# A two-pass adjacency kernel on one core: 32x32 blocks turned in place in eighteen resident slots, with products over four chunks

**Profiler page.** The page is one execution under the profiler, slowest core; times in us unless marked ns, Lnnn a source line. Parts: engine busy times, 40 slices in busy tenths (PEclk is TensorE's granted clock), DMA queues, the critical chain, the costliest instruction groups (busy, mean ns, idle before and its releaser), DMA issues.

```text
span 642.3 us, 15855 instructions
## 1 busy us (share of the span) xinstructions
PE 605.3 (94%) x7310; PEld 292.2 (46%) x7310; DVE 317.0 (49%) x347; ACT 138.9 (22%) x208; POOL 106.7 (17%) x126
## 2 busy tenths in 40 slices
PE   6899999999999999999999998999999999978774
PEld 4435545554554555455554566554443434313112
DVE  2577877757576876747586673212040402203004
ACT  2003260603305060421506054111000101001001
POOL 3055250401305050220505031100000000000000
PEclk9999999999999999999999999899999999999998
DMA  8998869595977959596895807999999999999992
GB/s 231 374 368 320 310 225 366 183 367 184 380 272 280 358 178 367 188 362 241 282 364 178 295 3 274 391 403 392 402 410 413 409 413 409 411 412 410 413 398 79
DMA packets 93221, 204.10 MB, mean 318 GB/s; under 512 B 14780, under 2 KB 14820, under 8 KB 93156
## 3 DMA queue, kind: packets, MB, share of 16 engines
q1 hardware_dynamic: 87556, 201.72, 84.1%
q10 hardware_dynamic: 5600, 1.38, 1.0%
HBM read 201.78 MB, written 1.31 MB: 316 GB/s over the span
## 4 chain that ended last, share of the span: by engine, by line
PE 80%; DMA 13%; DVE 3%; SPq 2%; ACT 1%; issue 1%; ACTq 0%
PE psum L755 34%; PE psum L852 22%; PE psum L940 12%; DMA slot<-in_adj_dram 6%; PE psum L860 5%; DMA cut_last<-in_adj_dram 3%; DMA cut<-in_adj_dram 3%; PE psum L796 2%; DVE cut L597 1%; DMA X<-in_x_dram 1%; PE psum L960 1%; PE psum L809 1%; PE psum L922 1%; PE psum L910 1%; SPq L253 1%; SPq L256 1%
## 5 line engine op out<-in xcount | busy, mean ns | idle before, releaser
L597 DVE STREAM_TRANSPOSE cut<-slot 128x2048 f32<-128x2048 f32 x80 | 177.8, 2280 | 62.6 <-PE psum L852 62.3
L755 PE MATMUL psum<-slot,E 128*64 128x512 f32 x888 | 201.7, 596 | 1.2 <-DMA slot<-in_adj_dram 0.8
L852 PE MATMUL psum<-cut,T 32*64 32x256 f32 x5120 | 147.9, 377 | 1.4 <-DVE cut L597 1.2
L852 PEld LDWEIGHTS psum<-cut,T 32*64 32x64 f32 x5120 | 115.1, 131 | 47.5 <-issue 30.2
L372 POOL COPY turned<-cut_last 32x1024 f32<-32x1024 f32 x80 | 82.7, 1034 | 252.7 <-PE psum L860 241.5
L755 PEld LDWEIGHTS psum<-slot,E 128*64 128x64 f32 x888 | 60.9, 137 | 123.2 <-issue 115.5
L415 ACT ACTIVATE turned<-cut_last 32x1024 f32<-32x1024 f32 x80 | 84.4, 1055 | 17.0 <-DVE cut_last L597 10.2
L406 ACT ACTIVATE T<-T 32x256 f32<-32x256 f32 x60 | 24.8, 414 | 239.1 <-DVE T L575 237.9
L698 DVE TENSOR_TENSOR T<-psum,dinv 128x256 f32<-128x256 f32 x10 | 4.2, 425 | 144.6 <-PE psum L960 144.2
L940 PE MATMUL psum<-slot,E 128*64 128x512 f32 x272 | 64.6, 596 | 6.2 <-DMA slot<-in_adj_dram 6.2
L940 PE MATMUL psum<-cut,E 128*64 128x512 f32 x224 | 53.4, 597 | 4.0 <-DMA cut<-in_adj_dram 4.0
(11 more groups left out here) (111 smaller groups left out, 295.5 us busy)
## 6 DMA issues: line engine op xcount, KB each, us to landing
slot<-in_adj_dram SPq DMA_DIRECT2D x136, 1024.0 KB, 8.7
cut<-in_adj_dram SPq DMA_DIRECT2D x35, 1024.0 KB, 17.3
cut_last<-in_adj_dram SPq DMA_DIRECT2D x10, 1024.0 KB, 13.5
turned<-in_adj_dram SPq DMA_DIRECT2D x10, 1024.0 KB, 17.5
X<-in_x_dram SPq DMA_DIRECT2D x5, 256.0 KB, 8.7
out_dram<-T ACTq DMA_DIRECT2D x10, 128.0 KB, 9.9
T<-in_L_gnn_W_u_dram ACTq DMA_DIRECT2D x2, 16.0 KB, 2.9
T<-in_L_gnn_W_i_dram ACTq DMA_DIRECT2D x2, 16.0 KB, 3.1
```

The costliest lines, as they stand in the source:

```text
L597: v.transpose(to.rearrange("p c (j k r) -> p j k c r", j=JB, r=Q32), slot[c % NS][:, :, :].rearrange("p k (j c r) -> p j k c r", j=JB, r=Q ...
L755: return mm(acc[half[b % 2], :], E[:, b, :], view[:, b % CB, :], start=(b < 2), stop=(b >= NB - 2))
L852: last = mm(acc[half[h], a, u * 2 * P:(u + 1) * 2 * P], T[step % 2][rows_a, jb, (c - a) % 4, :], cut[u][rows_a, c, h, :, jb * P:(jb + 1) * P],
```

**Starting point.**

| what | before |
|---|---|
| median time of three runs | 643.8 us |
| profiled execution: time, span | 644.01 us, 642.3 us |
| busy, share of the span: TensorE, its weight loads | 94%, 46% |
| VectorE, ScalarE, GpSimd | 49%, 22%, 17% |
| read from HBM | 201.78 MB, 316 GB/s over the span |
| chain that ended last: TensorE, transfers | 80%, 13% |

**Reference program.**

```python
# layer 0 (u for the first 2048 rows, i for the rest)
u = par_u[0] * par_u[1] * (diag_u[:, None] * x[:2048] @ W_u) + x[:2048]
i = par_i[0] * par_i[1] * (diag_i[:, None] * x[2048:] @ W_i) + x[2048:]
e = concatenate([u, i])
h = adj @ (adj.T @ e)
y = (h - mean(h)) * rsqrt(var(h) + 1e-5) * gamma + beta + x
x1 = layernorm(x + y)
# layer 1
dinv = rsqrt(adj.sum(axis=0) + 1.0)
z = dinv[:, None] * (x1 @ W)
o = relu(dinv[:, None] * (adj.T @ z + z) + b)
out = layernorm(x1 + o)
```

**Change tried.**

- The rows of `adj`, `x` and the output are grouped in fours: partition p of chunk q holds rows 512q + 4p to 512q + 4p + 3, in place of rows p of four blocks of 128. The column sums (degrees) and scales are brought into that order by small matmuls.
- All five loads of `x` are issued ahead of the first chunk.
- Two strips of eight slots and two last slots take the place of nine slots and the `cut` buffers. VectorE turns the 32x32 blocks in place, once TensorE has summed the chunk. The chunk's slot is free for the strip after next when the strip's products are done.
- A product of h takes 32 rows by 512 columns: one row block of four chunks.
- There are two rounds a strip. From strip 1 on each half of the products comes ahead of the half of the next strip's sums.
- The first eight chunks of the last strip are turned back, and both strips of the first pair are then swept from their slots. Twelve chunks of that pair are loaded again: eight of strip 0 as soon as the products of the strip before the last are done, and chunks 8 and 9 of both strips.
- The last strip's products over chunks 8 and 9 stand ahead of the first sweep of the second pass.

```diff
-NS = 9
-UNITS = 2
-UQ = 4
-SPARE = NB // CB * RES - NS
-T_ROUNDS = 4
+NF = 8
+T_ROUNDS = 2
...
-FIRST_CUTS = ([0, 1, 2, 3, 4, 5], [6, 7, 8, 9])
-CUTS = ([0, 1, 2, 3, 8, 9], [4, 5, 6, 7])
 WARM = 4
-LATE = 6
+
+FIRST = [(0, 0), (0, 1), (0, 2), (0, 3), (1, 0), (1, 1), (1, 2), (1, 3), (0, 4), (0, 5), (1, 4), (1, 5),
+         (0, 6), (0, 7), (1, 6), (1, 7), (0, 8), (1, 8), (0, 9), (1, 9)]
+FIRST_LOADS = [(s, q) for s, q in FIRST if s == 0 or q >= NF]
...
+    x_rows = x.rearrange("(q p k) f -> p q (k f)", p=P, k=CB)
+    out_rows = out.rearrange("(q p k) f -> p q (k f)", p=P, k=CB)
+    adj_rows = adj.rearrange("(q p k) j -> p q k j", p=P, k=CB)
...
-        slot = [sb(f"slot{i}", [P, CB, JW]) for i in range(NS)]
-        cut = [sb(f"cut{i}", [P, 4, 2, 2, JW]) for i in range(UNITS)]
-        cut_last = sb("cut_last", [P, 4, 2, JW])
-        turned = sb("turned", [P, 4, 2, JW])
+        slot = [sb(f"slot{i}", [P, NF, CB, JW]) for i in range(2)]
+        last_slot = sb("last_slot", [P, NQ - NF, CB, JW])
+        turned = sb("turned", [P, 4, NQ - NF, CB, JB, Q32])
...
-            return slot[(step * NQ + q) % NS]
-
...
+            return slot[step % 2][:, q] if q < NF else last_slot[:, q - NF]
+
+        def chunk_loaded(step, q):
+
+            return (slot_loaded[step % 2][q], step // 2 + 1) if q < NF else (last_loaded[q - NF], step + 1)
...
+        def place(m):
+
+            s, q = FIRST[m]
+            if q < NF:
+                return slot[s][:, q], slot_loaded[s][q], NJ // 2
+            if q == NF:
+                return last_slot[:, s], last_loaded[s], NJ
+            return turned[:, :, :, :, :, :].rearrange("p a h k j r -> p (a h k j r)")\
+                [:, s * CB * JW:(s + 1) * CB * JW].rearrange("p (k j) -> p k j", j=JW), turned_loaded[s], 0
+
...
-            load_x(1)
+            for g in range(1, NG):
+                load_x(g)
             for c in range(NJ * NQ):
-                if c >= NS:
-                    n = c - NS
-                    if n % NQ == NQ - 1:
-                        sp.wait_ge(t_done, n // NQ + 1)
-                    else:
-                        sp.wait_ge(chunk_summed, n // NQ * (NQ - 1) + n % NQ + 1)
-                    sp.wait_ge(chunk_cut, cuts_by(n))
-                load(slot[c % NS][:, :, :], slot_loaded[c % NS], c % NQ, (c // NQ + RES) % NJ)
-                if c + 2 < NG:
-                    load_x(c + 2)
-                if c == NS - 1:
+                step, q = c // NQ, c % NQ
+                if q < NF and step >= 2:
+                    sp.wait_ge(slots_used, step - 1)
+                elif q >= NF and step >= 1:
+                    sp.wait_ge(moved_act, step * len(ACT_MOVES))
+                    sp.wait_ge(moved_pool, step * len(POOL_MOVES))
+                load(chunk(step, q), chunk_loaded(step, q)[0], q, (step + RES) % NJ)
...
+            for s, q in FIRST_LOADS:
+                m = FIRST.index((s, q))
+                if q < NF:
+                    sp.wait_ge(slots_used, NJ - 1)
+                elif q == NF:
                     sp.wait_ge(moved_act, NJ * len(ACT_MOVES))
                     sp.wait_ge(moved_pool, NJ * len(POOL_MOVES))
-                elif m in (2, 5):
-                    sp.wait_ge(h_done, 1 if m == 2 else 2)
-                load_spare(m)
+                else:
+                    sp.wait_ge(h_done, 2)
+                load(place(m)[0], place(m)[1], q, s)
 
             for k in range(1, NJ // RES):
                 for m in range(RES * NQ):
...
+                    sp.wait_ge(chunk_swept, (k - 1) * RES * NQ + m + 1)
+                    view, landed, _ = place(m)
                     if (k, m) >= TAIL:
                         load(view, landed, *tail_part(m))
                     else:
-                        sp.dma_start(pair[m], adj_rows[:, m * WB:(m + 1) * WB, k * RES * JW:(k + 1) * RES * JW])\
-                          .then_inc(landed, 16)
+                        sp.dma_start(pair[m], adj_rows[:, m // 2, m % 2 * WB:(m % 2 + 1) * WB,
+                                                       k * RES * JW:(k + 1) * RES * JW]).then_inc(landed, 16)
...
+                    nc.gpsimd.tensor_copy(turned[c * Q32:(c + 1) * Q32, a].rearrange("p h k j r -> p (h k j) r"),
+                                          last_blocks[a * Q32:(a + 1) * Q32, :, c, :]).then_inc(moved_pool, 1)
...
-                dve.wait_ge(slot_loaded[c % NS], (c // NS + 1) * 16)
-                if q < UNITS * UQ:
-                    u = q // UQ
-                    if step >= 1 and q % UQ == 0:
-                        dve.wait_ge(unit_used, (step - 1) * UNITS + u + 1)
-                    to = cut[u][:, :, q % 2, q % UQ // 2, :]
+                if q < NQ - 1:
+                    dve.wait_ge(chunk_summed, step * (NQ - 1) + q + 1)
                 else:
-                    if step >= 1 and q == UNITS * UQ:
-                        dve.wait_ge(moved_act, step * len(ACT_MOVES))
-                        dve.wait_ge(moved_pool, step * len(POOL_MOVES))
-                    to = cut_last[:, :, q % 2, :]
-                v.transpose(to.rearrange("p c (j k r) -> p j k c r", j=JB, r=Q32),
-                            slot[c % NS][:, :, :].rearrange("p k (j c r) -> p j k c r", j=JB, r=Q32))\
-                 .then_inc(chunk_cut, 1)
+                    dve.wait_ge(t_done, step + 1)
+                parts = by_part(chunk(step, q))
+                v.transpose(parts, parts).then_inc(chunk_cut, 1)
+
+            def restore(q):
+
+                dve.wait_ge(h_done, 1)
+                parts = by_part(slot[(NJ - 1) % 2][:, q])
+                v.transpose(parts, parts).then_inc(restored, 1)
...
+                for q in range(NF):
                     cut_chunk(step * NQ + q)
                 copy_tT(step)
                 copy_t(step, step % 2)
+                for q in range(NF, NQ):
+                    cut_chunk(step * NQ + q)
...
+            restore(0)
             norm_h(0)
             norm_h(1)
+            restore(1)
             make_group(0)
+            restore(2)
             make_group(1)
             norm_h(2)
+            restore(3)
             make_group(2)
             norm_h(3)
+            restore(4)
             norm_h(4)
             make_group(3)
+            restore(5)
+            restore(6)
             make_group(4)
+            restore(7)
...
+            def turn_degrees():
+
+                pe.wait_ge(t_ready, 2 * NJ)
+                for jb in range(JB):
+                    for k in range(CB):
+                        last = mm(deg_turn[jb * Q32:(jb + 1) * Q32, k, :], ident[:, k::CB], deg[:, jb::JB],
+                                  start=True, stop=True)
+                last.then_inc(deg_turned, 1)
...
-            def h_group(step, u, jb):
+            def h_group(step, jb):
 
                 for c in range(4):
+                    cols = slice(jb * P + c * Q32, jb * P + (c + 1) * Q32)
                     for a in range(4):
                         rows_a = slice(a * Q32, (a + 1) * Q32)
                         for h in range(2):
-                            last = mm(acc[half[h], a, u * 2 * P:(u + 1) * 2 * P], T[step % 2][rows_a, jb, (c - a) % 4, :],
-                                      cut[u][rows_a, c, h, :, jb * P:(jb + 1) * P],
+                            last = mm(acc[half[h], a, :], T[step % 2][rows_a, jb, (c - a) % 4, :],
+                                      slot[step % 2][rows_a, h:NF:2, :, cols],
                                       start=False, stop=False, skip_group_check=True)
                 return last
 
...
+                each = JB // T_ROUNDS
                 for n in range(T_ROUNDS):
-                    u, jb = n * UNITS // T_ROUNDS, n * UNITS * JB // T_ROUNDS % JB
-                    if not final:
+                    if step == 0:
                         t_pairs(step + 1, n * HS // T_ROUNDS, (n + 1) * HS // T_ROUNDS)
                     if n == 0:
                         pe.wait_ge(t_ready, step * 2 + 2)
                         pe.wait_ge(spread_act, (step + 1) * len(ACT_COPIES))
                         pe.wait_ge(spread_dve, (step + 1) * len(DVE_COPIES))
-                    if jb == 0:
-                        pe.wait_ge(chunk_cut, cuts_of(step, range(u * UQ, (u + 1) * UQ)))
-                    for i in range(UNITS * JB // T_ROUNDS):
-                        last = h_group(step, u, jb + i)
-                    if jb + i == JB - 1:
-                        last.then_inc(unit_used if not final else h_done, 1)
+                        pe.wait_ge(chunk_cut, step * NQ + NF)
+                    for jb in range(n * each, (n + 1) * each):
+                        last = h_group(step, jb)
+                        if final and jb == 0:
+                            turn_degrees()
+                    if n == T_ROUNDS - 1:
+                        last.then_inc(slots_used if not final else h_done, 1)
+                    if step > 0 and not final:
```

(149 more changed lines are left out.)

44 lines of the change are left out of this document (12 added, 32 removed).

**Estimate beforehand.** TensorE was to bound the kernel up to about 395 us, then the transfers. With the first sweep near 406.5 and last load near 618, the span ends near 635.5, plus about 1.7: 637 us, range 629 to 647.

**Outcome.** Run time stayed within half a per cent, down by 0.43%.

The changed kernel takes 641.68 us (median of 12 runs, 639.73 to 642.61), the kernel before 643.79 us beside it. The ratio is 0.9957, with a 95% interval from 0.9941 to 0.9974: faster by 2.1 us, where 6.8 were forecast. The profiled execution has a span of 640.1 us.

The account below looks back on a forecast made before the run.

Parts of the forecast that it names:

- The transfers bound the second pass: From about 395 us on: 91 loads of 1 MB at 410 GB/s, 2.56 us each, bound the kernel before.
- Eighty-four loads of the second pass in place of 91: Second pass: eight re-loads moved ahead leave 84 loads, 18 us less if the first sweep starts no later.
- The start, with all of X loaded ahead of the first chunk: First strip: the X wait of 8.74 us comes forward, sums done near 38 in place of 44.7: -6.5 us.
- The copy exposed in each strip: Eight strips: the 0.70 us copy ahead of turning t is exposed, about +0.8 us each, +6.5 in all.
- the wider products: Products of h in ten strips: 0.09 of 3.64 us saved, four times a strip, -3.6 us in all.
- The last strip: Ahead of the first sweep: turning degrees +1.5 us, last products +3.6, less 3 of gaps that they fill.
- the 10 us for which the queue was to starve: First round: chunks freed every 2.6 us at best and eight transposes on VectorE starve the queue some 10 us.
- The way to a slower kernel: Strips: turning waits for each chunk's sum, products start 2 us late, start moves 16 us, time 650; slower given 0.16.

**Why the prediction was wrong.**

The forecast was 637 us and a gain of 6.8; the measured time is 641.68 and the gain 2.1. The time is inside the range given, the size of the gain is not what was forecast.

**The main cause: the end is set by the 80 loads of the later strips, which can't begin before the first sweep has freed a buffer, and the first sweep starts when it did.** It starts at 406.61 us (406.78 before). Behind it stand 80 loads of 2.56 us, 205 us, in both kernels. Before, the remaining re-loads stood in front of them, but they were few: of nine re-loads asked for by 404.7 us (9.4 MB), 7.6 MB had been moved when the first of the 80 was asked for at 409.66 (285, 387 and 386 GB/s in the windows from 388.6 on), which leaves 1.9 MB, and two more were asked for at 425.8. That is 3.8 loads, 9.7 us. The change leaves about one: of the 2.1 MB asked for at 403.8 us, 1.1 MB had been moved by 408.59. With the first sweep where it was, the transfers could gain no more than the other 2.8 loads, some 7 us. That the first sweep sets the end is seen where it came sooner: in the profiled execution of a kernel that makes t of the first strip ahead of two of the turns it started at 405.11 us, and the last load landed at 621.2 in place of 623.3.

**What it gave back: the queue runs shallow in the first round.** In both kernels a load of the second pair follows the sweep that frees its buffer. The first round's sweeps come in ones and twos, with up to 3.7 us of normalization or waiting between them. Laying one load of 2.56 us behind each freed buffer, by the ends of the sweeps in the trace and with 2 us until its data move, gives 6.2 us of empty queue in the changed kernel, and a last landing near 621.5 (an estimate from those rows; 623.28 was measured). The kernel before, counted in the same way without its stock of 3.8 loads, would have 8.6 us of empty queue and end at 625.0; with the stock it measured 625.17. So the stock of re-loads cost it almost nothing: it ran in holes that were there anyway. With four of the eight re-loads asked for only after the last products, the kernel took 641.63 us, the same time, with the rate of the first round up from 356 to 405 GB/s; with all eight asked for so late it took 11.9 us more. That shows both halves: the moved loads matter only beyond those that the idle queue takes for free.

**A part of the 2.1 us is TensorE's clock, which the forecast did not treat.** In the kernel before it was at 0.79 on average from 396 to 412 us, and the first two sweeps took 4.55 us; at 1.00 in the changed kernel they took 3.65. So 0.9 us of the 1.1 us by which the first of the 80 loads was asked for sooner is the clock. The profiled execution of the changed kernel lost about as much of it in the first strip (0.50 from 44 to 48 us). Of 19 further executions of the kernel before, ten had a mean clock of 0.991 or 0.992 and a median of 642.5 us, nine had 0.984 to 0.989 and 645.3 us; the changed kernel's twelve had 0.990 to 0.996. Against the ten alone the gain is 0.8 us. No run tried the clock by itself.

Point by point:

- *The transfers bound the second pass, at 2.56 us a load.* Right: 410 GB/s from 462 us on, and the count of loads forecast the landing with all eight held back within 2 us. The Trainium skill, in Perfetto Trace Analysis, section Roofline, puts a single core's limit at its 16 DMA engines, about 435 GB/s in all. The trace stays at 94% of that.
- *Eighty-four loads of the second pass in place of 91, 18 us less, 10 of them given back, so 7 to 8 us and a last landing near 618.* This is the step that failed. The 18 us were taken off the old landing at 625 us, as if every load taken out shortened a queue that ran on without a gap. With only four loads for the 16 us ahead of the first sweep it ran at 184 GB/s from 392 to 408. Counted from the first load that a sweep can release (408.6), and with 2 us until its data move (an estimate; a 16 KB load of weights lands 2.9 us after its issue), 80 loads end at 615.4 at best, or 616 behind the one re-load still moving, and to 623.3 it is 7 to 8 us more. Of these the count of freed buffers gives 5.5 to 6.1; the other 2 us are not accounted for. The term was forecast at -7 to -8 us; the last landing moved by -1.9, of which 1.1 us because the first of the 80 loads was asked for that much sooner. The other 0.2 to 0.3 us of the gain lie in the tail behind it.
- *The start, with all of X loaded ahead of the first chunk, -6.5 us.* Wrong: -0.3 at the end of the first strip, and -1.2 and -1.7 in two executions of the same first strip in which the clock stayed at 1.00. X was ready sooner, and TensorE had the first strip's sums at 39.9 us in place of 44.7. But VectorE turned eight chunks, 17.6 us in a row from 24.4, ahead of the copy of the sums, so the copy began at 41.9; then the second strip's chunks 8 and 9 could be asked for only once chunks 8 and 9 of the first had been moved (60.6), and the second of them was the last thing waited for, until 69.9. With t made ahead of two of the turns the strip ended at 82.11 us, but it ended at 82.12 in an execution with the order unchanged; TensorE was at the full clock in both. So that order by itself is not shown to gain anything at the end of the strip. The clock, at 0.50 from 44 to 48 us, goes with 0.9 to 1.4 us (83.55 against 82.64 and 82.12).
- *The copy exposed in each strip, +0.8, and the wider products, -0.09 in 3.64 us.* The sizes hold: 0.77 us from the end of the sums to turning t, and 7.05 in place of 7.28 us for twice 3.64. A strip is 0.25 us longer for both together. Over eight strips that would be +2.0; it came to +0.6, since in the kernel before one strip took 38.25 us in place of 36.80; its cause was not found. The forecast had +2.9 for both.
- *The last strip: +1.5 for turning the degrees, +3.6 for the last products ahead of the first sweep, less 3 of waits that they fill.* Here TensorE gained 0.5 us from the last strip's first product to the first sweep (27.2 before, 26.7 after): turning the degrees took 1.38, the last products 3.74, of which 3.43 had stood in the first round before, and they filled waits. The clock helped: from 395 to 407 us it was 0.78 before, and by the lengths of the same groups of matmuls that cost the kernel before 2.4 us ahead of its first sweep (an estimate from those rows). The first sweep came out at 406.6 us, where 406.5 was forecast, but by errors that cancel: 6.2 us too much gain at the start, 2.3 us too much cost in the strips, 3.6 us too much in the last one.
- *Turning the resident chunks back, as a part of the 10 us for which the queue was to starve.* TensorE waits for it twice, 1.3 us each time, and that does delay freeing: with the turning left out the first round ended 3.0 us sooner beyond the shift of its start (0.9 us), the last load landed at 620.3 in place of 623.3, 214.6 us behind the first sweep in place of 216.7, and the time was 1.9 us less (ratio to the kernel before 0.9924, 0.9891 to 0.9957, which overlaps the 0.9941 to 0.9974 of the changed kernel). It isn't the whole loss: by the same count of freed buffers 4.4 us of empty queue remain, from the matmuls of the normalization between the sweeps. That part was not tried by itself.
- *The way to a slower kernel: VectorE falls behind and each strip's products start 2 us late.* It did not come: the eight turns end with the sums, and the products waited 0.0 us for them. The turn in place takes 2279 ns a chunk, 2280 before. The Trainium skill, in Vector Engine (DVE) Microarchitecture Reference, section 3.8, has the transpose sustain one element per cycle and lane. At the 0.96 GHz that the Trainium skill, in Perfetto Trace Analysis, section Engine Utilization, gives for VectorE that would be an estimated 2.13 us for 2048 elements; the measured 2279 ns lie 7% above it, wherever the output lies.

**What to carry to other kernels.**

In a stretch bound by transfers, count the loads from the moment that the first of them can be asked for, and not from where the queue happened to start; loads moved ahead of a wait are worth only what the queue could not have done inside that wait. Then ask how fast buffers come free behind it: a stock of loads that need no freed buffer hides an uneven pace, and taking the stock away shows the holes. When two passes have different limits, a gain ahead of the second pays only if it moves the event that releases the second's transfers. And before a gain of a microsecond is put down to an edit, read the granted clock of the same stretch in both traces, and look for the same gain in a run that lacks the edit.

**What the runs showed of the hardware.**

- The DMA share does not show a shallow queue. In the first round it is 0.99 at 356 GB/s with loads asked for one by one, 1.03 at 405 GB/s with a stock, with loads of the same size and form. GB/s has to be read beside it.
- Turning 32x32 blocks in place costs the same as turning into another buffer (2279 and 2280 ns for 128x2048), and the loads ran at 399 and 405 GB/s beside 21.5 and 20.1 us of VectorE work in 52, of which 12.8 and 11.4 us were turning.
- Products of 32 rows by 512 columns, with the moving data in runs of 32 elements from four chunks, took 7.05 us for what 256 columns in runs of 128 did in 7.28.
- The granted clock moved times that look like an edit's. The same small products took 1.94 us at 0.50 and 1.08 us at 1.00, and the first strip ended at 83.55 us in the execution with the fall and at 82.12 and 82.64 us in two without it.
